# Reordering copies in a pipelined attention stack: split, k, v and the FFN statistics

**Profile.** How to read it: one execution, slowest core, us unless ns; L and a number is a source line. 1 busy time by engine, 2 the same in 40 slices (tenths; PEclk the granted TensorE clock), 3 DMA queues, 4 the chain that set the end, 5 groups by cost and what they waited for, 6 DMA issues and landing times.

```text
span 2851.2 us, 70309 instructions
## 1 busy us (share of the span) xinstructions
PE 2523.7 (89%) x27016; PEld 2024.0 (71%) x27016; DVE 1915.1 (67%) x3364; ACT 1707.9 (60%) x4821; POOL 1174.6 (41%) x732
## 2 busy tenths in 40 slices
PE   4898999999779998999989998999968989999995
PEld 3777777777557776777767776777756777777774
DVE  5777777777366665666656665666657777777773
ACT  2777777777545554555545554555547677777773
POOL 5888777777330001000010000000069787777771
PEclk8999999999989999999999999999979999999998
DMA  4111111111100000000000000000001111111111
GB/s 119 31 35 30 29 35 27 35 31 31 29 27 9 7 4 10 9 8 7 1 13 9 7 4 10 9 8 7 1 13 32 31 31 33 30 31 31 33 32 36
DMA packets 81798, 65.28 MB, mean 23 GB/s; under 512 B 38983, under 2 KB 64371, under 8 KB 81523
## 3 DMA queue, kind: packets, MB, share of 16 engines
q1 hardware_dynamic: 81523, 61.57, 8.8%
HBM read 10.17 MB, written 2.10 MB: 4 GB/s over the span
## 4 chain that ended last, share of the span: by engine, by line
PE 69%; DVE 12%; issue 9%; ACT 6%; DMA 1%; SPq 1%; POOL 0%; DVEq 0%; POOLq 0%; ACTq 0%
PE ps_z L901 8%; PE ps_qk L868 7%; PE ps_qk L245 5%; PE ps_z L339 5%; PE ps_v L887 5%; PE ps_s L316 4%; PE ps_t L356 3%; PE ps_z L289 3%; PE ps_w L926 3%; PE ps_v L245 3%; PE ps_w L917 2%; PE ps_t L326 2%; DVE ca_nmax L1222 2%; PE ps_w L931 2%; PE ps_t L887 2%
## 5 line engine op out<-in xcount | busy, mean ns | idle before, releaser
L776 POOL TENSOR_TENSOR rn<-ss,minus_half 128x16 f32<-128x16 f32 x128 | 373.5, 2918 | 157.3 <-DVE ss L665 154.3
L488 ACT ACTIVATE probs<-ps_s,nmax 128x128 f32<-128x128 f32 x1024 | 361.0, 374 | 78.1 <-DVE nmax L676 77.3
L1061 ACT COPY ca_pt<-ps_t 128x128 f32<-128x128 f32 (+3 forms) x384 | 163.2, 425 | 332.1 <-PE ps_t L887 331.9
L770 POOL TENSOR_TENSOR t<-t 128x1024 f32<-128x1024 f32 x128 | 303.6, 2372 | 17.1 <-DVE t L653 16.7
L901 PE MATMUL ps_z<-ca_pt,va 128*64 128x128 f32 x4608 | 307.2, 278 | 0.9 <-DVE ca_z L1200 0.9
L868 PE MATMUL ps_qk<-qm 64*128 64x512 f32 (+2 forms) x1152 | 278.4, 367 | 5.8 <-ACT ca_p L1085 5.8
L1311 POOL TENSOR_SCALAR xn<-x,ca_mv,ca_rstd 128x128 f32<-128x128 f32 x32 | 24.9, 793 | 620.3 <-PE ps_qk L942 620.2
L868 PE MATMUL ps_s<-qm 64*128 64x512 f32 (+2 forms) x1152 | 278.3, 367 | 0.0
L901 PEld LDWEIGHTS ps_z<-ca_pt,va 128*64 128x64 f32 x4608 | 246.4, 137 | 43.9 <-issue 37.5
L608 POOL TENSOR_TENSOR ln_ve<-ln_mv,eps_t 128x4 f32<-128x4 f32 x16 | 3.2, 202 | 637.5 <-DVE ln_mv L601 637.4
L1085 ACT ACTIVATE ca_p<-ps_qk,ca_nmax 128x128 f32<-128x128 f32 (+7 forms) x256 | 189.9, 742 | 117.0 <-DVE ca_nmax L1222 114.4
(11 more groups left out here) (194 smaller groups left out, 6790.2 us busy)
## 6 DMA issues: line engine op xcount, KB each, us to landing
v_mix<-v_cur SPq DMA_DIRECT2D x248, 128.0 KB, 2.3
m_cur<-m_sb SPq DMA_DIRECT2D x32, 256.0 KB, 2.5
h<-y SPq DMA_DIRECT2D x32, 128.0 KB
h<-y SPq DMA_DIRECT2D x32, 127.0 KB
result<-x SPq DMA_DIRECT2D x4, 512.0 KB, 4.2
x<-in_x_in SPq DMA_DIRECT2D x4, 448.0 KB, 7.2
cos_t<-in_rot_cos SPq DMA_DIRECT2D x2, 512.0 KB, 5.6
sin_t<-in_rot_sin SPq DMA_DIRECT2D x2, 512.0 KB, 5.9
```

Source lines behind the costliest of these rows:

```text
L488: e = sc.activation(probs[:, h, :], ps_s[:, P * h:P * h + P], ACT.Exp, bias=nmax[:, v % 2, h:h + 1], accum_out=rsum[:, v % 2, h:h + 1])
L770: g.tensor_tensor(t1[:, s % 2, :, :, :], t1[:, s % 2, :, :, :], t2[:, :, :, :], ALU.add)\
L776: g.tensor_tensor(rn[:, :], ss[:, :], minus_half[:, :], ALU.pow).then_inc(S["powered"], 1)
L1061: sc.copy(ca_pt[:, i % 2, h, GROUP * g:k1, :], ps_t[:, 0:P * (k1 - GROUP * g)])\
```

**Old kernel.**

| | before |
|---|---|
| time, median of 3 runs | 2854.01 us |
| the profiled execution: its time, its span | 2853.17 us, 2851.2 us |
| TensorE (PE) busy | 2523.7 us, 89% |
| VectorE (DVE) busy | 1915.1 us, 67% |
| ScalarE (ACT) busy | 1707.9 us, 60% |
| GpSimd (POOL) busy | 1174.6 us, 41% |
| granted TensorE clock, mean share of full | 0.972 |

**Task.**

```python
def _layer(x, wqkv, qs, ksc, wo, lg, lb, w1, b1, w2, b2):
    h = shift_token(x)                       # half of the channels come from the token before
    q, k, v = jnp.split(h @ wqkv, 3, axis=-1)
    q, k, v = (to_heads(q), to_heads(k), to_heads(v))          # 8 heads of 64
    q, k = l2norm(q) * qs, l2norm(k) * ksc
    q, k = rotary_xpos(q, k)
    o = local_attention(q, k, v)             # windows of 64: the own one and the one before
    x = x + o.transpose(0, 2, 1, 3).reshape(b, n, INNER) @ wo
    h = layernorm(shift_token(x)) * lg + lb
    a, g = jnp.split(h @ w1 + b1, 2, axis=-1)
    return x + (a * gelu(g)) @ w2 + b2
...
x = x + 0.5 * stack(layernorm(x))            # stack: two _layer calls
x = x + causal_attention(layernorm(x))
x = x + 0.5 * stack(layernorm(x))
```

**Modification.** The semaphore of the tile's high part is counted up twice, once after the first ScalarE copy and once after the last, and the two VectorE subtractions wait for one count each. In slots with k = 0 or 3, ScalarE copies k of unit s-2 before it squares unit s. The copy of v of unit s moves from the end of slot s (at k = 0, from behind the exponentials) to slot s+1, behind square and k copy. The VectorE statistics of the FFN move ahead of the q copy at k = 0.

```diff
@@ place_tile, ScalarE
-                sc.copy(h_hi[0:W, par, :, 0:P], src[0:W])
+                sc.copy(h_hi[0:W, par, :, 0:P], src[0:W]).then_inc(S["h_hi"], 1)
                 sc.copy(h_hi[W:P, par, :, 1:P + 1], src[W:P])
@@ ScalarE
-                def v_out():
-                    act.wait_ge(S["v_made"], U + s + 1)
-                    if s >= B:
-                        act.wait_ge(S["z_made"], U + s - B + 1)
-                        act.wait_ge(v_prev[k], 16 * ((NT - 1) * p + i))
-                    sc.copy(v_cur[:, k, :], ps_v[:, :]).then_inc(S["v_ready"], 1)
+                def v_out(u):
+                    act.wait_ge(S["v_made"], U + u + 1)
+                    if u >= B:
+                        act.wait_ge(S["z_made"], U + u - B + 1)
+                        act.wait_ge(v_prev[u % B], 16 * ((NT - 1) * p + u // B))
+                    sc.copy(v_cur[:, u % B, :], ps_v[:, :]).then_inc(S["v_ready"], 1)
...
-                if unit(s):
+                late = k in (0, 3)
+                if unit(s) and not late:
                     square()
                 if unit(s - 2):
                     k_out(s - 2)
+                if unit(s) and late:
+                    square()
+                if unit(s - 1):
+                    v_out(s - 1)
                 if unit(s - 3):
                     p_out(s - 3)
...
-                if unit(s) and k == 0:
-                    v_out()
...
-                if unit(s) and k:
-                    v_out()
@@ place_rest, VectorE
-                    dve.wait_ge(S["h_hi"], N + m + 1)
                     par, src = m % 2, ps_w[:, :].rearrange("p (b t) -> p b t", b=B)
+                    dve.wait_ge(S["h_hi"], 2 * (N + m) + 1)
                     v.tensor_tensor(h_lo[0:W, par, :, 0:P], src[0:W], h_hi[0:W, par, :, 0:P], ALU.subtract)
+                    dve.wait_ge(S["h_hi"], 2 * (N + m) + 2)
                     v.tensor_tensor(h_lo[W:P, par, :, 1:P + 1], src[W:P], h_hi[W:P, par, :, 1:P + 1],
                                     ALU.subtract).then_inc(S["h_ready"], 1)
@@ VectorE
                     invert(s - 3)
+                if k == 0 and tile(i - 2):
+                    hidden_stats(i - 2)
                 if unit(s - 2):
                     q_out(s - 2)
                 if unit(s):
                     rotate_cos()
                 if unit(s - 4):
                     add_attention(s - 4)
-                if k == 0 and tile(i - 2):
-                    hidden_stats(i - 2)
                 if unit(s):
                     rotate_sin()
```

**Predicted.** TensorE was taken to set each slot's pace, idling for copies at three places a tile. Gains of 0.35, 0.6 and 0.45 us make 1.4 us a tile, 45 us over 16 tiles in two stacks: 2809 us (2788 to 2830).

**Outcome.** New time over old: 0.9984, so close to no change.

| | before | after |
|---|---|---|
| median | 2853.49 us (2851.29 to 2855.89, 20 runs) | 2848.59 us (2845.42 to 2851.92, 20 runs) |
| ratio to before | | 0.9984, 95% interval 0.9977 to 0.9990 |
| span of the profiled execution | 2851.2 us | 2846.5 us |

A forecast was written before the change was run, and what follows sets the result against it.

The forecast's parts named there:

- two TensorE waits of 0.75 and 0.90 us go, but only 0.35 us stays: Slot with the tile split: both waits vanish, but the square starts only 0.3 us sooner; 0.35 of 1.65 us counted.
- The trace blamed the q copy, but the k copy released the scores: Split slot: k's copy ends at 2509.00, just before the scores; k ahead of the square removes 0.90 us.
- In the third slot, taking v from before the square is worth 0.45 us: Third slot: 0.47 us passes before the scores; v no longer standing before the square gains 0.45 us.
- In the first slot q goes behind 1.2 us of statistics, and of 0.83 us waiting 0.6 stays: Slot after the split: q is copied behind about 1.2 us of statistics; 0.6 of 0.83 us is gained.
- Every tile was taken as the steady one, 32 times: All 16 tiles in two stacks: 1.4 us gained in each, 45 us together.
- That v's copy moves a slot later was given no price: Copy of v: its lateness has no term in the 2809 us, only in the slower case of 2873 us.
- The way it could end slower, the statistics holding q back while v's lateness takes the other gains: Head of the first slot: statistics delay q by 1.2 us past the scores' possible start; 2873 us, slower chance 0.04.

**Why the prediction was wrong.**

The prediction was 2809 us, and the changed kernel takes 2848.59 us. **The main cause: the FFN statistics at the head of their slot wait for a transfer, the copy of y with half of its channels shifted by one token, which lands some 10 us after its issue, and q and the scores wait behind them.** With the statistics alone put back, and all the rest of the change kept, the kernel took 2818.87 us, 30 us less. With the statistics kept at the head but reading data that need no transfer it took 2816.69 us, and with the transfer itself made about twice as fast, its half of 127 partitions cut into 112 and 15, 2808.71 us.

One steady tile, in three stretches, shows each step (in brackets the gain). The times are differences between rows of the traces: from the first ScalarE copy of the tile split to the first gate, from there to the first slot's scores, and from there to the next tile's split.

| stretch | before | forecast gain | changed kernel | statistics put back | copy made faster |
|---|---|---|---|---|---|
| split to first gate | 14.12 us | 0.35 | 13.77 (0.35) | 13.77 (0.35) | 13.76 (0.36) |
| gate to the first slot's scores | 5.08 us | 0.6 | 4.73 (0.35) | 4.17 (0.91) | 4.26 (0.82) |
| scores to the next split | 24.94 us | 0.45 | 24.62 (0.32) | 24.62 (0.32) | 24.62 (0.32) |
| whole tile | 44.14 us | 1.4 | 43.12 (1.02) | 42.56 (1.58) | 42.64 (1.50) |

The changed kernel's tile here is one of its shortest: of its 16 steady tiles 12 take 43.07 to 43.34 us, and four, with waits of over 1 us for the landing, 43.87 to 44.21.

- *In the slot of the split, two TensorE waits of 0.75 and 0.90 us go, but only 0.35 us stays, since the gate still comes late.* Right in mechanism and size. In that slot the scores start 1.21 us sooner after the split (4.64 against 5.85 us), and the gate only 0.35 us sooner. Once the statistics were put back, TensorE stood 0.88 us idle for that gate.
- *The trace blamed the q copy, but the k copy released the scores.* Borne out: with k copied ahead of the square that idle time of 0.90 us is gone.
- *In the third slot, taking v from before the square is worth 0.45 us.* Nearly right: the stretch that holds it gained 0.32 us, in the changed kernel and with the statistics put back.
- *In the first slot q goes behind 1.2 us of statistics, and of 0.83 us waiting 0.6 stays.* This step failed. It priced the statistics by VectorE's time and took for granted that their data were there. In the profile before they waited for nothing, but only because they started 13.24 us after the copy's issue, and the copy takes some 10 us to land: 3 us of slack, not shown as a wait. They started 5.87 us after the first gate then; at their new place VectorE is ready for them 2.48 us after it. These 3.4 us used up the slack, and the landing became the release. VectorE's time itself cost little: with the same work at the same place on data that need no transfer the kernel was 32 us faster, and with the copy made faster this stretch gained 0.82 us, more than the 0.6 forecast and 0.09 less than with the statistics put back.
- *Every tile was taken as the steady one, 32 times.* This step failed too, and added to the loss. The first tile with an FFN in each stack waits 4.27 and 5.47 us for the landing, where the kernel before waited 1.52 and 1.39; from split to split these two tiles take 43.18 us instead of 41.05 and 45.45 instead of 40.29, 7.3 us more. With the statistics put back, the tiles of the first layer's first half, in which VectorE also takes the statistics of the normalisation at the stack's entry, gained 0.86 us (43.8 against 44.66), and the whole kernel 35 us instead of 45.
- *That v's copy moves a slot later was given no price, except in the way to end slower.* The sum left it out. SyncE issues v's two transfers ahead of the shifted copy. Before, the copy's issue began 0.02 to 0.03 us after the last addition to y, in every tile. In the changed kernel it began 0.25 us after it in 15 of 32 tiles, behind v's issues, and 0.5 to 1.2 us after it in five. Four of these are the tiles that wait over 1 us: there the second of v's issues took 1.25 to 1.51 us instead of 0.60. Summed over the tiles the issue came 7.9 us later than before, an estimate from these rows of the most that the late v adds by this path; it was not tried alone.
- *The way it could end slower, the statistics holding q back while v's lateness takes the other gains, was put at 2873 us.* It named the right place, but as 1.2 us of engine time. The move alone, in the kernel before, cost 8 us (2861.89 us): in steady tiles the statistics waited 0.1 to 0.3 us, but k still came later than q, and the loss lay in the first FFN tile of each stack, 2.5 and 4.5 us. It is the other parts of the change, which bring k and the gate forward, that turn the landing into the limit of every tile, and the move's price from 8 into 30 us.

Of the changed kernel's gain, the 12 tiles behind the first FFN tile bring 7.7 us in the first stack and 7.3 us in the second, from split to split, and the two first FFN tiles take 7.3 us away; that leaves 7.7 us, and the two profiled spans differ by 4.7. The other 3.0 us lie between the last split of the first stack and the first of the second, a stretch that holds the causal attention and took 1419.08 us instead of 1416.11. In the other runs it took 1413.44 to 1416.76 us; why it was longer here is open.

That the kernel with the faster copy takes 2808.71 us, almost the 2809 us forecast, is partly luck. Some 8 us of its gain lie where the kernel before waited for the landing too, which no step of the forecast counted: its first FFN tiles take 38.22 and 38.30 us instead of 41.05 and 40.29, and its end, from the last split, 123.8 us instead of 127.3. The tiles with the entry statistics gained less than forecast.

**What to carry to other kernels.**

Before an operation is moved forward, find when each of its inputs arrives, transfers too: a wait that does not show in a profile says only that the old place was late enough. The distance from the issue to the first use (13.24 us here), less the time from the issue to the landing (some 10 us), is the distance by which the use can move. And price a bundle of moves with the others already made: a move that costs 8 us alone cost 30 us once the others had used up the slack beside it.

**What the hardware showed that was not expected.**

The two halves of one copy within the on-chip memory, 128 KB from 128 partitions and 127 KB from 127, both in rows of 256 bytes, ran at very different rates. In the 0.8 us of the 128-partition half 167 GB/s were moved, at 0.82 of the 16 DMA engines' time; the 127-partition half went at 17 GB/s for some 7 us, at 0.08 of the engines' time, which is 1.3 engines of 16. With the second half cut into 112 and 15 partitions, the whole copy was through within 4.5 us of its first issue. The Trainium skill, "DMA: Bandwidth & Descriptors", section "Why a DMA increments its semaphore by 16 and not by 1", says that a transfer is spread over the largest number of engines up to 16 that divides the sizes of the slowest dimensions of both its sides, and names 127 partitions as a case that falls to one engine. The trace fits, with 0.08 of the engines' time before the cut, near to one engine of 16, and the stretch of some 7 us gone after it.

The slow half also held up the queue that issued it. In 28 of the 32 tiles a third transfer follows, of the one row that comes from the tile before, and SyncE needed 6.5 to 6.6 us to issue it, as here in the changed kernel:

```profile
2551.76 0.71 SPq L1355 DMA_DIRECT2D h<-y  x1
2552.51 6.55 SPq L1357 DMA_DIRECT2D h<-y  x1
```

With the half of 127 partitions cut, the same issue took 0.67 to 0.72 us.
